# Down stage of an NF4 feed-forward layer: raw blocks loaded in place of their high and low parts, four S slots, and additions of weight blocks on GpSimd

**Profile.** One profiled execution on the slowest core, in us unless ns is written; L12 is line 12 of the kernel. 1 busy time (PEld: TensorE's weight loads), 2 busy tenths in 40 slices (PEclk: granted clock), 3 DMA queues, 4 the chain that ended last, 5 costly groups with the idle time before them and its releaser, 6 DMA issues.

```text
span 1775.6 us, 18715 instructions
## 1 busy us (share of the span) xinstructions
PE 1635.7 (92%) x7468; PEld 1334.8 (75%) x7468; DVE 725.1 (41%) x1015; ACT 931.7 (52%) x1136; POOL 9.1 (1%) x11
## 2 busy tenths in 40 slices
PE   4879999999999999999999999999199888798997
PEld 1657788888888888888888888887178776686786
DVE  3777787421221211111111122222355556566577
ACT  2345576986666666666666666663133222232320
POOL 1000000000000000000000000000000000000000
PEclk7889999999999999999999999999599999898999
DMA  9765223342232333322222223225376557666766
GB/s 374 278 238 183 105 102 112 89 123 87 86 89 91 93 91 91 92 87 86 86 87 86 87 87 92 92 63 173 128 287 251 198 178 273 211 203 213 280 224 227
DMA packets 126887, 267.30 MB, mean 151 GB/s; under 512 B 9928, under 2 KB 60488, under 8 KB 126800
## 3 DMA queue, kind: packets, MB, share of 16 engines
q1 hardware_dynamic: 126800, 266.10, 44.5%
HBM read 210.45 MB, written 55.61 MB: 150 GB/s over the span
## 4 chain that ended last, share of the span: by engine, by line
PE 69%; DVE 11%; DMA 10%; ACT 5%; issue 4%; SPq 1%; DVEq 0%; ACTq 0%
PE ps L1425 17%; PE ps L1424 17%; PE ps L1426 17%; DMA t_raw<-w_d 7%; PE ps L1467 3%; PE ps L1468 3%; PE ps L1469 3%; ACT s_hi L822 2%; PE ps L1348 2%; PE ps L1349 2%; PE ps L1350 2%; DVE s_raw L1174 2%; PE ps L1310 2%; DMA wmod<-wmod 1%; DVE t_raw L1186 1%
## 5 line engine op out<-in xcount | busy, mean ns | idle before, releaser
L1424 PE MATMUL ps<-ffn_in_hi,w_hi 128*128 128x512 f32 x1344 | 523.8, 390 | 0.0
L1426 PE MATMUL ps<-ffn_in_hi,w_lo 128*128 128x512 f32 x1344 | 523.0, 389 | 0.0
L1425 PE MATMUL ps<-ffn_in_lo,w_hi 128*128 128x512 f32 x1344 | 522.9, 389 | 0.0
L633 ACT ACTIVATE decoded<-decoded 128x1024 f32<-128x1024 f32 (+1 forms) x441 | 467.8, 1061 | 14.0
L1467 PE MATMUL ps<-t_hi,s_hi 128*128 128x512 f32 x616 | 250.3, 406 | 84.6 <-DVE s_lo L1179 45.5
L1424 PEld LDWEIGHTS ps<-ffn_in_hi,w_hi 128*128 128x128 f32 x1344 | 252.3, 188 | 52.5 <-DVE h_tile L1129 0.3
L1426 PEld LDWEIGHTS ps<-ffn_in_hi,w_lo 128*128 128x128 f32 x1344 | 252.2, 188 | 52.5
L1425 PEld LDWEIGHTS ps<-ffn_in_lo,w_hi 128*128 128x128 f32 x1344 | 252.3, 188 | 52.0
L882 DVE SCALAR_TENSOR_TENSOR decoded<-decoded,w_scale 128x1024 f32<-128x1024 f32 (+1 forms) x63 | 77.3, 1226 | 504.3 <-ACT decoded L633 504.3
L1468 PE MATMUL ps<-t_lo,s_hi 128*128 128x512 f32 x616 | 246.9, 401 | 0.0
L1469 PE MATMUL ps<-t_hi,s_lo 128*128 128x512 f32 x616 | 246.4, 400 | 0.0
(11 more groups left out here) (101 smaller groups left out, 1204.0 us busy)
## 6 DMA issues: line engine op xcount, KB each, us to landing
s_raw<-h_d SPq DMA_DIRECT2D x96, 704.0 KB, 5.8
wmod<-wmod SPq DMA_DIRECT2D x12, 2048.0 KB, 11.2
h_d<-h_tile SPq DMA_DIRECT2D x88, 256.0 KB, 2.6
t_raw<-w_d SPq DMA_DIRECT2D x88, 256.0 KB, 4.0
codes<-w12q SPq DMA_DIRECT2D x41, 512.0 KB, 3.7
w_d<-decoded SPq DMA_DIRECT2D x22, 512.0 KB, 4.0
t_raw<-w_d SPq DMA_DIRECT2D x22, 512.0 KB, 3.9
w_scale<-w3s SPq DMA_DIRECT2D x43, 256.0 KB, 5.3
```

The lines of the kernel that those rows point to most:

```text
L633: act.activation(ACC[npar][0:rows, :], src[0:rows, :], ACT.Prelu, bias=bias, scale=sign, alpha=slope).then_inc(line_ready, 1)
L1424: pe.matmul(acc, RH[ring][:, k, :], HH[:, b, k, :], start=(k == 0), stop=False)
L1425: pe.matmul(acc, RH[ring][:, k, :], HL[:, b, k, :], start=False, stop=False)
L1426: last = pe.matmul(acc, RL[ring][:, k, :], HH[:, b, k, :], start=False, stop=(k == C - 1))
```

**Starting point.**

- Median of three runs: 1778.89 us (1774.51 to 1784.38)
- Profiled execution, its own time: 1777.36 us
- Span of the trace: 1775.6 us
- Mean granted TensorE clock: 0.962
- PE busy: 1635.7 us, 92%
- DVE, ACT, POOL busy: 725.1, 931.7 and 9.1 us
- Moved by DMA: 267.30 MB, 151 GB/s in the mean

**Task.**

```python
mod = (silu(c) @ wmod).reshape(4, 6, 1, -1)
sa, ca, ga, sb, cb, gb = (mod[:, i] for i in range(6))
ga = (2 * (ga >= 0) - 1) * maximum(abs(ga), 0.25)          # gb likewise
h = layernorm(x) * (1 + ca) + sa                           # x: (4, 512, 1024)
w = weight * (32x32 block sum of mask > 0)                 # (1024, 1024)
x = x + ga * einsum('bsk,nk->bsn', h, w)
h = layernorm(x) * (1 + cb) + sb
w1, w2, w3 = NF4_TABLE[q] * scale (one scale per 64 inputs)
u = silu(einsum('bsd,hd->bsh', h, w1)) * einsum('bsd,hd->bsh', h, w2)   # hidden 2752
x = x + gb * einsum('bsh,dh->bsd', u, w3)
```

**Patch.** Raw blocks are loaded where their high and low parts will stand: the two blocks of an S tile fill the space of `SH` and `SL`, the two blocks of a T chunk that of `TH` and `TL`. There are four such S slots, loaded three tiles ahead, when the product tile that used the slot before is done. T chunks are loaded in units of two. The additions for T go to GpSimd. The T chunks of the first product are placed so that six of them can be loaded while the tail chunk of the up stage is multiplied; S tile 0 is loaded before the last store of chunk 20; and the first eight down tiles each wait for the PSUM bank that they need. `X2` has six slots in place of three. In the attention stage the masks are loaded first, the fifth and sixth pieces of `wmod` follow the weights at once, and the order of work on PE, ACT and DVE at its start follows that.

```diff
             ("m7", ((1, 2), (2, 2)), -1, ((2, 1), (2, 2)), 1),
             ("m5", ((1, 1), (1, 2)), 1, ((2, 2),), 0)]
 JT = BATCH * SEQ // P // 2
-UNITS = [(0, 1), (2,), (3, 4), (5, 6), (7, 8), (9,), (10,), ()]
+UNITS = [(0, 1), (2, 3), (4, 5), (6, 7), (8, 9), (10,)]
 
 
 STEPS = [(-1.0, 14.499998092651367, 2.455698251724243), (-1.0, 13.264100074768066, 2.3341846466064453),
...
     MSUM = at("mask_sums", [C, D // MASK_B], F32, ST + 40)
     MCOL, BMASK = (at(n, [D // MASK_B], F32, ST + kb) for n, kb in (("mask_column", 41), ("block_mask", 41.25)))
 
-    chunk_kb = [[128, 132, 156] + [4 * i for i in range(4)] + [64 + 4 * i for i in range(4)],
-                [16 + 4 * i for i in range(HC)]]
+    chunk_kb = [[128, 132, 140, 144, 148, 156, 0, 4, 8, 12, 64], [16 + 4 * i for i in range(HC)]]
     TH = [[at(f"t_hi_{i}_{k}", [HALF], F32R, kb) for k, kb in enumerate(chunk_kb[i])] for i in range(2)]
     TL = [[at(f"t_lo_{i}_{k}", [HALF], F32R, kb + 2) for k, kb in enumerate(chunk_kb[i])] for i in range(2)]
-    TR = [at(f"t_raw_{i}", [2, HALF], F32, 182 + 4 * i) for i in range(2)]
-    SR = [[at(f"s_raw_{i}_{k}", [HC, P], F32, kb + 5.5 * k) for k in range(2)] for i, kb in enumerate((171, 140))]
-    SH = [at(f"s_hi_{i}", [HC, P], F32R, kb) for i, kb in enumerate((160, 190))]
-    SL = [at(f"s_lo_{i}", [HC, P], F32R, kb + 5.5) for i, kb in enumerate((160, 190))]
+    TR = [[at(f"t_raw_{i}_{k}", [2, HALF], F32, kb) for k, kb in enumerate(chunk_kb[i])] for i in range(2)]
+    slot_kb = (176, 160, 187, 68)
+    SH = [at(f"s_hi_{i}", [HC, P], F32R, kb) for i, kb in enumerate(slot_kb)]
+    SL = [at(f"s_lo_{i}", [HC, P], F32R, kb + 5.5) for i, kb in enumerate(slot_kb)]
+    SR = [at(f"s_raw_{i}", [2, HC, P], F32, kb) for i, kb in enumerate(slot_kb)]
     C22, C21, C11 = (at(f"c_{n}", [JT, HALF], F32, kb) for n, kb in (("22", 80), ("21_then_12", 96), ("11", 112)))
     C12 = C21
     GB = [at(f"ffn_gate_{i}", [HALF], F32, kb) for i, kb in enumerate((136, 138, 152, 154))]
-    X2 = [at(f"x2_{i}", [HALF], F32, kb) for i, kb in enumerate((60, 62, 201))]
+    X2 = [at(f"x2_{i}", [HALF], F32, kb) for i, kb in enumerate((171, 173, 60, 62, 199, 201))]
...
 
             load_x(0)
             load_x(1)
+            for j in range(4):
+                load_mask(j)
             for j in range(3):
                 load_wmod(j)
-            for j in range(2):
-                load_mask(j)
+            load_weight(0)
             load_wmod(3)
-            for j in range(2):
+            for j in range(1, 4):
                 load_weight(j)
-            for j in range(2, 4):
-                load_mask(j)
-            for j in range(2, 4):
-                load_weight(j)
+            load_wmod(4)
+            load_wmod(5)
             sp.wait_ge(mask_step, MASK_STEPS + 2)
             load_x(2)
             load_x(3)
             load_x(EXTRA)
-            for j in range(4, 7):
-                load_wmod(j)
+            load_wmod(6)
             load_early(0)
             load_wmod(7)
             load_wmod(8)
...
                 sp.dma_start(w3_d[bass.ds(w3_chunk(c, kind) * P, P), :], ACC[par][:]).then_inc(w3_stored, 16)
 
             def load_s(m):
-                p = m % 2
-                if m >= 2:
-                    sp.wait_ge(s_lo, m - 1)
-                for n, (r, half) in enumerate(PRODUCTS[m // JT][1]):
+                p = m % 4
+                if m >= 4:
+                    sp.wait_ge(m_done, m - 3)
+                blocks = PRODUCTS[m // JT][1]
+                for n, (r, half) in enumerate(blocks):
                     tile = (half - 1) * TILES + (r - 1) * JT + m % JT
-                    sp.dma_start(SR[p][n][:].rearrange("p c k -> p (c k)"),
+                    sp.dma_start(SR[p][:, 1 - n].rearrange("p c k -> p (c k)"),
                                  h_d[tile * P:(tile + 1) * P, :]).then_inc(s_raw_loaded[p], 16)
 
-            def load_t(g):
-                q, i, k = g % 2, g // HC, g % HC
-                if g >= 2:
-                    sp.wait_ge(t_lo, g - 1)
+            def load_t(i, u):
+                if i >= 2:
+                    sp.wait_ge(m_done, JT * (i - 1))
                 blocks = PRODUCTS[i][3]
-                if one_row(i):
-                    row = ((blocks[0][0] - 1) * HC + k) * P
-                    sp.dma_start(TR[q][:].rearrange("p a n -> p (a n)"), w3_d[row:row + P, :]).then_inc(t_raw_loaded[q], 16)
-                else:
-                    for n, (half, d) in enumerate(blocks):
-                        row = ((half - 1) * HC + k) * P
-                        sp.dma_start(TR[q][:, n, :], w3_d[row:row + P, (d - 1) * HALF:d * HALF]).then_inc(t_raw_loaded[q], 16)
+                for k in UNITS[u]:
+                    if one_row(i):
+                        row = ((blocks[0][0] - 1) * HC + k) * P
+                        sp.dma_start(TR[i % 2][k][:].rearrange("p a n -> p (a n)"), w3_d[row:row + P, :]).then_inc(t_raw_loaded[u], 16)
+                    else:
+                        for n, (half, d) in enumerate(blocks):
+                            row = ((half - 1) * HC + k) * P
+                            sp.dma_start(TR[i % 2][k][:, 1 - n, :], w3_d[row:row + P, (d - 1) * HALF:d * HALF]).then_inc(t_raw_loaded[u], 16)
 
             def up_io(c, cpar):
 
...
+                    load_s(0)
                 store_h(c, 3)
 
...
                 up_io(c, c % 2)
-            load_t(0)
-            load_t(1)
+            sp.wait_ge(stage_done, 1 + FULL)
+            for u in range(3):
+                load_t(0, u)
             sp.wait_ge(w3_stored, 16 * CH)
-            for k in range(2):
-                sp.wait_ge(h_stored[k], 16 * FULL * TPB // 2)
-            load_s(0)
-            load_t(2)
-            load_t(3)
             load_s(1)
-            for b in range(TPB):
+            store_h(FULL, 0)
+            for u in range(3, len(UNITS)):
+                load_t(0, u)
+            for b in range(1, TPB):
                 store_h(FULL, b)
-                for g in {0: (4, 5, 6), 1: (7, 8), 2: (9, 10), 3: ()}[b]:
-                    load_t(g)
-
             sp.wait_ge(stage_done, 1 + CH)
-            sp.wait_ge(h_made, TPB * (CH + 1))
+            load_s(2)
...
+
             def down_io(m):
                 i, j = m // JT, m % JT
-                if m + 2 < MTILES:
-                    load_s(m + 2)
-                if i + 1 < len(PRODUCTS):
-                    for k in UNITS[j]:
...
-                        if f == 2 * JT - 1:
-                            load_gates(1)
-
+                if m + 3 < MTILES:
+                    load_s(m + 3)
+                if i + 1 < len(PRODUCTS) and j < len(UNITS):
+                    load_t(i + 1, j)
+                if m >= 2:
+                    finish_io(m - 2)
+
+            load_s(3)
+            load_t(1, 0)
             load_gates(2)
-            for f in range(3):
+            for f in range(len(X2)):
                 load_x2(f)
-            for m in range(MTILES):
+            for m in range(1, MTILES):
                 down_io(m)
-            for f in finals_of(MTILES - 1):
-                store_out(f)
+            finish_io(MTILES - 2)
+            finish_io(MTILES - 1)
             sp.wait_ge(out_stored, 16 * len(FINALS))
 
         @block.gpsimd
...
+
+            def t_add(i, k):
+                if TWO_T[i]:
+                    pool.wait_ge(t_raw_loaded[k // 2], t_loads(i, k // 2))
+                    op = ALU.add if PRODUCTS[i][4] > 0 else ALU.subtract
+                    raw = TR[i % 2][k]
+                    pool.tensor_tensor(raw[:, 1, :], raw[:, 1, :], raw[:, 0, :], op).then_inc(t_added, 1)
+
+            for i in range(len(PRODUCTS)):
+                for k in range(HC):
+                    t_add(i, k)
 
...
             def s_high(m):
-                p = m % 2
+                p = m % 4
                 if TWO_S[m // JT]:
                     act.wait_ge(s_added, s_adds(m))
                 else:
                     act.wait_ge(s_raw_loaded[p], s_loads(m))
-                if m >= 2:
-                    act.wait_ge(m_done, m - 1)
-                act.activation(SH[p][:], SR[p][0][:], ACT.Copy).then_inc(s_hi, 1)
+                act.activation(SH[p][:], SR[p][:, 1], ACT.Copy).then_inc(s_hi, 1)
 
             def t_high(i, k):
-                g = i * HC + k
                 if TWO_T[i]:
                     act.wait_ge(t_added, t_adds(i, k))
                 else:
-                    act.wait_ge(t_raw_loaded[g % 2], t_loads(g))
-                if i >= 2:
-                    act.wait_ge(m_done, JT * (i - 1))
-                act.activation(TH[i % 2][k][:], TR[g % 2][:, 0, :], ACT.Copy).then_inc(t_hi, 1)
+                    act.wait_ge(t_raw_loaded[k // 2], t_loads(i, k // 2))
+                act.activation(TH[i % 2][k][:], TR[i % 2][k][:, 1, :], ACT.Copy).then_inc(t_hi, 1)
 
             def copy_product(m):
...
                     act.wait_ge(out_stored, 16 * JT)
```

(199 more changed lines are left out.)

**Predicted.** The prediction took TensorE to bound the kernel almost everywhere, with the change acting where it stands still. Gains of 35 + 35 + 15 + 6 = 91 us gave 1,688 us, range 1,660 to 1,718 us.

**Outcome.** New time over old: 0.9437, so faster.

The changed kernel takes 1679.57 us (1678.61 to 1679.66, four runs) against 1779.68 us, a ratio of 0.9437 with a 95% interval of 0.941 to 0.9464: about 100 us less. The profiled execution has a span of 1676.8 us and a mean granted clock of 0.987.

A forecast was written before the change was run, and what follows sets the result against it.

The forecast's parts named there:

- the gap before the first down tile: One TensorE wait of 39.1 us before the down stage; about 4 us was to remain, so 35 us was counted as gain.
- the waits in the down stage: TensorE waits for the low part of S; four slots filled three tiles ahead should remove about 35 of 45.5 us.
- the clock: Down stage: without stalls the clock should stay near 1.00 rather than 0.94, giving back some 15 us.
- the attention stage: The 11.6 us wait for wmod goes, but masks now delay other loads; 6 us gain.
- GpSimd has room: T additions: some 0.95 us each on GpSimd, 11 in a product of 60 us; VectorE sheds 0.69 us for each.
- the risk: GpSimd and VectorE hold each other up in SBUF; T additions over 6 us each, 1,800 us; slower by over 0.5%: 0.02.
- DMA did not limit: Down stage: DMA ran at 238 GB/s with a share of 0.67 and must go about a sixth faster.
- The last product: End of the down stage: VectorE needs 7.4 us per tile, as much as TensorE; a reason for keeping about 10 us stalls.

**Why the prediction was right, and where its reason was not.**

**The main cause.** T in place, that is, raw weight blocks loaded straight into the space of their high and low parts, is the main cause of the gain. With T put back to two raw slots and the four S slots kept, the kernel took 1735.4 us, 56 us more than the 1679.6 us of the changed kernel (61 by the ratios, 0.9778 against 0.9437 of the kernel before beside each). With both other parts undone instead (two raw and two split S slots, additions on VectorE), it took 1689.2 us, 10 us more (14 by the ratios). Before, SyncE waited 199 us from 1235 us on for `t_lo` steps to empty a raw T slot, and the S steps on VectorE and ScalarE stood behind T steps that waited for these loads. The loads of S stood behind those of T too, but VectorE waited for one only once after 1290 us, 4.9 us. In place, a whole set of T is loaded once its product is done, without a wait for any single step. The run with two raw slots also has the order of steps around the tail chunk close to that before, so its 56 us are for T in place together with the order that this allows.

**The sum** was close in total and in its terms. Forecast were 35 us for the gap before the first down tile, 35 for the waits in the down stage, 15 for the clock and 6 for the attention stage, 91 in all; measured by stage 36.8, 35.1, 18.6 (all that the stage had lost outside its waits, the clock for the most part) and 7.5. 1,688 us were predicted and 1679.6 measured.

**The gap before the first down tile** went for more than one reason. From the last matmul of the tail chunk to the first matmul of the second down tile it took 48.9 us before and 19.6 in the changed kernel. With T back in two raw slots it took 31.5: the first tile began 0.2 us after the tail and then waited for its T chunks one by one. So T in place accounts for some 12 of these 29 us. The rest goes with the first tiles waiting for one bank each and not for all activations, with the four S slots and with the additions off VectorE; moved alone in the kernel before, the additions took 9.4 us off the gap. What the wait for one bank is worth by itself no run shows.

**The step that failed** is the reason given for the 35 us of waits in the down stage, "With four S slots filled three tiles ahead, about 35 of the 45.5 us should go". The size was right by luck, the cause was not. With S back in two raw and two split slots and all else as changed, PE waited only 9.2 us for its low part and 4.8 us for T's, and the kernel took 1690.3 us. With four S slots but two raw slots for T it still waited 31.5 us for S and 19.4 us for T. The wait was booked on S, because the S step came last, while its root was the T chunk ahead of it in the order of VectorE and ScalarE.

**GpSimd has room, but is no relief in the changed kernel.** A T addition on GpSimd was put at 0.95 us, from an operation with 2,048 columns; it measured 1.66, and 1.26 at the shortest. VectorE did shed 0.69 us for each, but its other steps became longer: `t_lo` 1.02 us in place of 0.69, the addition for S 1.82 in place of 1.62. In all VectorE was busy for 723.0 us with the additions on GpSimd and 723.1 us with them on VectorE, and the times, 1679.6 and 1677.6 us, are the same within the intervals of their ratios (0.941 to 0.9464, 0.9437 to 0.9469). In the kernel before, with two raw T slots, the same move alone gained 10.8 us (1763.2 against 1774.0), and VectorE's busy time fell from 725.1 to 703.8 us. The form of the risk was foreseen in the prediction, that the two engines hold each other up in SBUF; its size was far from the 6 us an addition that would have made the kernel slower: 11 additions filled at most 23.6 of 60 us.

**DMA did not limit.** The same 267.30 MB moved in a shorter stage: 281 GB/s at a share of 0.85 in a stretch in which PE was busy for all of 60 us. A T transfer took 6.3 us to land in place of 4.0. Two loads at the start of the stage lie on the chain that ended last: one of a T chunk of the first product, issued at 1235 us behind a store of the tail, took 5.24 us ahead of a wait of 4.92 us, and that of S tile 2, issued at 1251 us after the tail's stores, took 6.44 us and led to a wait of 3.93 us.

**The last product** was named as a risk, as it has as much VectorE work per tile as TensorE work, 7.4 us. It cost no wait on PE; the last matmul came 7.3 us before the end, where it had been 8.1.

**The attention stage** gained 7.5 us, near the 6 forecast, but by another way: the wait for wmod fell from 14.8 to 7.5 us in all, the wait for the layer norm's rows from 14.1 to 10.2, while 20.9 us of waiting for mask sums, which now come first, lie beside the chain that ended last, which ran through the transfer of wmod until 22.4 us. With this part alone put back the kernel took 1685.5 us.

**What to carry to other kernels.**

A wait is booked on the step that came last. Before more slots are given to that operand, read what the engine that did the step was waiting for just before; here it was the raw slot of the other operand. Loading raw data into the place of its result, where the step can work in place, made the buffer here as deep as the result's at no cost in memory, and took a wait per chunk out of the orders of SyncE, VectorE and ScalarE, which serve the other operand too. Moving an element-wise step from VectorE to GpSimd is worth measuring against leaving it: here all of the busy time came back on VectorE with T in place (723.0 against 723.1 us), and part of it with two raw slots (703.8 against 725.1).

**What the runs showed of the hardware that was not expected.**

VectorE and GpSimd held each other up one instruction at a time. GpSimd and then VectorE in the changed kernel, start and us:

```profile
1439.93 4.88 POOL L620 TENSOR_TENSOR t_raw<-t_raw 128x512 f32<-128x512 f32 x2 [21.44 <-DMA t_raw<-w_d]
```

```profile
1433.59 1.62 DVE L1175 TENSOR_TENSOR s_raw<-s_raw 128x1408 f32<-128x1408 f32 x1
...
1439.40 1.62 DVE L1180 TENSOR_TENSOR s_lo<-s_raw,s_hi 128x1408 fp32r<-128x1408 f32 x1
1440.94 2.72 DVE L1175 TENSOR_TENSOR s_raw<-s_raw 128x1408 f32<-128x1408 f32 x1
```

The same addition takes 1.62 us alone and 2.72 us while GpSimd adds, and the two GpSimd additions take 2.44 us each, where the shortest of the 55 took 1.26. The `s_lo` step at 1439.40 us, which had begun before GpSimd's, kept its 1.62 us. With the additions on VectorE and GpSimd idle all 77 `t_lo` steps lay between 0.680 and 0.694 us; with it adding, up to 1.794.

The Trainium skill, page "SBUF — State Buffer", section "SBUF: two separate sides", says that the port pair which the two engines share is an exclusive lock, which a VectorE operation with two SBUF inputs takes against a GpSimd operation that reads SBUF, and that the later one waits in full. The trace agrees: both engines' steps grew while the other ran, by 1.1 to 1.2 us, close to the 1.26 us of the shortest GpSimd addition.

The granted clock followed the waits. After PE's wait of 3.93 us that ended at 1263.14 us in the changed kernel, most matmuls until 1267.5 us came 0.43 us apart and then 0.23 again, the two levels of 1.2 and 2.4 GHz. In the down stage before, 18 waits with 45.5 us went with 27.7 us lost outside the waits, at a mean clock of 0.95; after, four waits with 10.4 us went with 9.1 us, at 0.99.
